# Adjacency times state as seven block products, with the combinations of state blocks on GpSimd

**Profile.** The page is one execution under the profiler, slowest core; times in us unless marked ns, Lnnn a source line. Parts: engine busy times, 40 slices in busy tenths (PEclk is TensorE's granted clock), DMA queues, the critical chain, the costliest instruction groups (busy, mean ns, idle before and its releaser), DMA issues.

```text
span 1441.7 us, 19541 instructions
## 1 busy us (share of the span) xinstructions
PE 1400.0 (97%) x7249; PEld 1173.6 (81%) x7249; DVE 1047.8 (73%) x2087; ACT 715.4 (50%) x1124; POOL 46.5 (3%) x45
## 2 busy tenths in 40 slices
PE   7999999999899999999999999999999999999995
PEld 6998899998778777778777778777778777778774
DVE  5799998889647776667776667786666776544666
ACT  5988677877444444433443444343444333443322
POOL 0000000000000000000000000000000000000000
PEclk9999999999999999999999999999999999999998
DMA  6022111111333223343413232433224252001222
GB/s 219 30 88 89 58 46 59 59 45 60 103 73 88 66 59 79 97 118 81 133 49 81 70 106 71 134 97 80 73 74 117 59 146 59 17 13 30 59 55 63
DMA packets 110271, 111.94 MB, mean 78 GB/s; under 512 B 35936, under 2 KB 98144, under 8 KB 108256
## 3 DMA queue, kind: packets, MB, share of 16 engines
q1 hardware_dynamic: 109248, 109.88, 27.0%
q10 hardware_dynamic: 928, 0.79, 0.2%
HBM read 55.06 MB, written 31.46 MB: 60 GB/s over the span
## 4 chain that ended last, share of the span: by engine, by line
PE 86%; DVE 9%; issue 2%; ACT 2%; POOL 0%; POOLq 0%; DVEq 0%; ACTq 0%
PE upper L1140 28%; PE lower L1122 25%; PE lower L1140 18%; PE upper L396 7%; PE upper L353 3%; PE lower L363 2%; DVE logits L615 2%; DVE logits L609 2%; DVE pT_lo L603 1%; ACT logits L486 1%; PE lower L374 1%; PE lower L448 1%; DVE adjT_hi L592 0%; ACT pT_hi L502 0%; PE upper L334 0%
## 5 line engine op out<-in xcount | busy, mean ns | idle before, releaser
L1122 PE MATMUL lower<-adjT_hi,state_hi 128*128 128x512 f32 x768 | 302.7, 394 | 1.8 <-issue 1.8
L1122 PE MATMUL lower<-adjT_hi,state_lo 128*128 128x512 f32 x768 | 302.7, 394 | 0.0
L1415 DVE SCALAR_TENSOR_TENSOR reset<-reset,adj_rows 128x512 f32<-128x512 f32 x96 | 66.4, 692 | 168.6 <-ACT reset L1277 168.6
L1122 PEld LDWEIGHTS lower<-adjT_hi,state_hi 128*128 128x128 f32 x768 | 143.6, 187 | 37.5 <-issue 2.0
L1122 PEld LDWEIGHTS lower<-adjT_hi,state_lo 128*128 128x128 f32 x768 | 143.6, 187 | 35.5
L1241 ACT ACTIVATE aT_hi<-lower 128x512 fp32r<-128x512 f32 x96 | 57.1, 595 | 209.6 <-PE lower L1122 209.6
L1140 PE MATMUL upper<-aT_lo,gate_hi 128*128 128x512 f32 x384 | 151.8, 395 | 0.0
L1140 PE MATMUL upper<-aT_hi,gate_hi 128*128 128x512 f32 x384 | 151.7, 395 | 0.0
L1140 PE MATMUL upper<-aT_hi,gate_lo 128*128 128x512 f32 x384 | 151.7, 395 | 0.0
L1296 ACT ACTIVATE cand<-lower,bias 128x512 f32<-128x512 f32 x96 | 66.1, 689 | 137.8 <-DVE adj_rows L1434 103.7
L1267 ACT ACTIVATE adj_rows<-upper,bias 128x512 f32<-128x512 f32 x96 | 66.1, 688 | 133.1 <-PE upper L1140 130.4
(11 more groups left out here) (147 smaller groups left out, 3182.7 us busy)
## 6 DMA issues: line engine op xcount, KB each, us to landing
state_rows<-late_rows SPq DMA_DIRECT2D x256, 64.0 KB, 2.0
state_rows<-x_rows SPq DMA_DIRECT2D x8, 1024.0 KB, 7.1
adj_rows<-x_turned_rows SPq DMA_DIRECT2D x64, 128.0 KB, 3.4
x_in<-in_x_dram SPq DMA_DIRECT2D x7, 1024.0 KB, 5.6
x_rows<-x_rows SPq DMA_DIRECT2D x7, 1024.0 KB, 6.6
adj_rows<-late_rows SPq DMA_DIRECT2D x112, 64.0 KB, 2.0
out_dram<-x_rows SPq DMA_DIRECT2D x7, 1024.0 KB, 4.5
mixed_rows<-mixed SPq DMA_DIRECT2D x12, 512.0 KB, 2.6
```

What stands on the lines that cost most here:

```text
L1122: last = nc.tensor.matmul(lower[q][:, :], w, m, start=(i == 0), stop=(i == len(prods) - 1))
L1415: nc.vector.scalar_tensor_tensor(out=reset[:, o, :], in0=reset[:, o, :], scalar=1.0, in1=hT[s][:, o, half(c)], op0=ALU.add, op1=ALU.mult). ...
```

**Starting point.**

- median of 3 runs: 1443.06 us (1442.16 to 1444.53)
- the profiled execution, its own time: 1443.46 us
- its span in the profile: 1441.7 us
- TensorE busy: 1400.0 us (97%)
- Vector engine busy: 1047.8 us (73%)
- ScalarE busy: 715.4 us (50%)
- GpSimd busy: 46.5 us (3%)
- share of the chain that ended last, TensorE: 86%

**Reference program.**

```python
h = x
for _ in range(T):                                  # T = 3
    a_in = jnp.einsum('nm,bmd->bnd', in_mat, h)     # in_mat and out_mat are both adj
    a_out = jnp.einsum('nm,bmd->bnd', out_mat, h)
    av = jnp.concatenate([a_in, a_out], axis=-1)
    z = jax.nn.sigmoid(_lin(av, w3_w, w3_b) + _lin(h, u3_w, u3_b))
    r = jax.nn.sigmoid(_lin(av, w4_w, w4_b) + _lin(h, u3_w, u3_b))
    hv = jnp.tanh(_lin(av, w5_w, w5_b) + _lin(r * h, u5_w, u5_b))
    h = (1.0 - z) * h + z * hv
```

**Patch.** From the second turn on, adjacency times state is made of seven products of half-size blocks (Winograd's form of Strassen's), accumulated in four banks, with partial sums that the Vector engine adds from PSUM and SBUF. The four combinations of adjacency blocks (T1 to T4) are made once by the Vector engine. The four combinations of state blocks (S1 to S4) are made in every turn by GpSimd from the turned rows; ScalarE and the Vector engine split them in high and low parts, as they do with the three plain blocks. All of the U3 products of a turn now come ahead of its W3 products. The scaling of the layer norms moves from the Vector engine to ScalarE. The test of the adjacency for bits beyond the high part is a product and a ScalarE sum in place of a Vector maximum. Some buffers lie over others, and one of the two halves of a state is turned in the following turn.

```diff
+        def bit_product(t):
+            if t < 2:
+                for g in range(2):
+                    dve.wait_ge(stored[g], 32)
+                    dve.wait_ge(x1_turned_ready, 4)
+            else:
+                dve.wait_ge(bits_summed, t - 1)
+            nc.vector.scalar_tensor_tensor(out=bit_products[t % 2], in0=adj_rows[:, t, :], scalar=1.0, in1=adj_rows[:, t, :],
+                                           op0=ALU.subtract, op1=ALU.mult).then_inc(bits_ready, 1)
...
+    SEVEN = ("A11 B11", "S2 T2", "S1 T1", "A12 B21", "S3 T3", "A22 T4", "S4 B22")
...
+        def combine(n, inner):
+            pool.wait_ge(h_lo_ready, parts_ready(n) + len(PLAIN))
+            for which, a_, b_, op in (("S1", "A21", "A22", ALU.add), ("S3", "A21", "A11", ALU.subtract),
+                                      ("S2", "S1", "A11", ALU.subtract), ("S4", "A12", "S2", ALU.subtract)):
+                if which in ("S2", "S4"):
+                    pool.wait_ge(combined, len(COMBINED) * n + COMBINED.index(which))
+                nc.gpsimd.tensor_tensor(fresh(which, inner), fresh(a_, inner), fresh(b_, inner), op).then_inc(combined, 1)
...
+            def seven_products(n):
+                def multiply(which, bank, fresh_bank):
+                    l, r = which.split()
+                    for m in range(GROUP):
+                        for part, v in ((h_hi, 0), (h_lo, 1)):
+                            last = nc.tensor.matmul(lower[bank][:, :], left(part, v, l)[:, m, :], right(r)[:, m, :],
+                                                    start=(fresh_bank and m == 0 and part is h_hi),
+                                                    stop=(m == GROUP - 1 and part is h_lo), skip_group_check=True)
+                    last.then_inc(product_done, 1)
+                pe.wait_ge(h_lo_ready, parts_ready(n))
+                pe.wait_ge(cand_ready, 4 * n - 4 + 1)
+                multiply("A11 B11", 0, True)
+                pe.wait_ge(cand_ready, 4 * n - 4 + 2)
+                pe.wait_ge(mixes_ready, 4)
+                multiply("S2 T2", 1, True)
+                pe.wait_ge(cand_ready, 4 * n - 4 + 3)
+                multiply("S1 T1", 2, True)
+                pe.wait_ge(first_kept, n)
+                multiply("A12 B21", 0, False)
+                pe.wait_ge(sum_ready, summed(n, "U2"))
+                multiply("S3 T3", 1, False)
+                pe.wait_ge(cand_ready, 4 * n - 4 + 4)
+                multiply("A22 T4", 3, True)
+                pe.wait_ge(sum_ready, summed(n, "C22"))
+                multiply("S4 B22", 2, False)
...
+            def update(n):
+                for c in range(HALVES):
+                    for o in range(KC):
+                        q = 2 * c + o
+                        if isinstance(n, int) and n == 0:
+                            pe.wait_ge(shared.mixed_ready, NT * BATCHES)
+                        else:
+                            pe.wait_ge(r_ready, 4 * n - 4 + q + 1)
+                        pe.wait_ge(hT_lo_ready, 4 * n + 2 * c + 2)
+                        gate(upper[q][:, :], weights(U3, o, hT_hi, hT_lo, half(c)), True, False)
+                for c in range(HALVES):
+                    pe.wait_ge(aT_lo_ready, 4 * n + 3 + c)
+                    for o in range(KC):
+                        gate(upper[2 * c + o][:, :], weights(W3, o, aT_hi, aT_lo, half(c)), False, True).then_inc(z_done, 1)
...
+        def rows_hi(n, inner, coming):
+            if n:
+                act.wait_ge(product_done, product(n, SEVEN[-1]))
+            else:
+                act.wait_ge(adj_done, 4)
+            if inner:
+                act.wait_ge(back_loaded, 256 * n)
+            else:
+                act.wait_ge(rows_loaded, 16 * (coming + 1))
+            for which in PLAIN:
+                nc.scalar.activation(laid(left(h_hi, 0, which), inner), fresh(which, inner), ACT.Copy).then_inc(h_hi_ready, 1)
+        def combined_hi(n, inner, parts):
+            for which in parts:
+                act.wait_ge(combined, len(COMBINED) * n + COMBINED.index(which) + 1)
+                nc.scalar.activation(laid(left(h_hi, 0, which), inner), fresh(which, inner), ACT.Copy).then_inc(h_hi_ready, 1)
...
+            if n == 0:
+                neighbours_hi(n, 0)
                 act.wait_ge(hT_loaded[0], 128)
                 for c in range(HALVES):
                     next_state_hi(n, 0, c)
-            for b, q in units:
-                elu_exp(b, q)
-            neighbours_hi(n, 1)
-            if inner:
-                state_hi(n)
-            elif not last:
-                rows_hi(n, coming)
+                neighbours_hi(n, 1)
+            else:
+                part(elu_exp, 0)
+                first_hi(n)
+                sum_high(n, "C22")
+                part(elu_exp, 1)
+                sum_high(n, "C21")
+                sum_high(n, "C12")
+            if not last:
+                rows_hi(n, inner, coming)
+            part(unit_scale, 0)
             update(n, 0)
+            if not last:
+                combined_hi(n, inner, ("S1", "S3"))
             if inner:
                 act.wait_ge(hT_ready, 4 * n)
             elif not last:
@@ -1325,14 +1521,21 @@
             if not last:
                 next_state_hi(n, s, 0)
             update(n, 1)
+            if not last:
+                combined_hi(n, inner, ("S2", "S4"))
             reset_gate(n, 0)
             reset_parts(n, 0)
+            if not last:
+                next_state_hi(n, s, 1)
+            part(unit_scale, 1)
+            if b is not None:
+                result_scale(b)
             reset_gate(n, 1)
             candidate(n, 0)
             reset_parts(n, 1)
             candidate(n, 1)
             if not last:
-                next_state_hi(n, s, 1)
+                keep_first(n + 1)
...
+        def add_first(n):
+            dve.wait_ge(first_kept, n)
+            dve.wait_ge(product_done, product(n, "S2 T2"))
+            nc.vector.tensor_tensor(partial["U2"], lower[1][:, :], first_product, ALU.add).then_inc(sum_ready, 1)
+        def add_third(n):
+            dve.wait_ge(product_done, product(n, "S3 T3"))
+            nc.vector.tensor_tensor(partial["U3"], lower[1][:, :], first_product, ALU.add).then_inc(sum_ready, 1)
+        def add_product(n, which, bank, to, done):
+            dve.wait_ge(product_done, product(n, done))
+            dve.wait_ge(sum_ready, summed(n, to))
+            nc.vector.tensor_tensor(partial[which], lower[bank][:, :], partial[to], ALU.add).then_inc(sum_ready, 1)
+        def first_lo(n):
+            dve.wait_ge(aT_hi_ready, 4 * n + 1)
+            dve.wait_ge(sum_ready, summed(n, "U3"))
+            nc.vector.tensor_tensor(aT_lo[:, 0, half(0)], lower[0][:, :], f32(aT_hi[:, 0, half(0)]),
+                                    ALU.subtract).then_inc(aT_lo_ready, 1)
+        def sum_low(n, which):
+            f, c = int(which[1]) - 1, int(which[2]) - 1
+            dve.wait_ge(aT_hi_ready, 4 * n + ("C22", "C21", "C12").index(which) + 2)
+            nc.vector.tensor_tensor(aT_lo[:, f, half(c)], partial[which], f32(aT_hi[:, f, half(c)]),
+                                    ALU.subtract).then_inc(aT_lo_ready, 1)
+        def parts_lo(n, inner, parts):
+            for which in parts:
+                dve.wait_ge(h_hi_ready, part_ready_at(n, which))
+                nc.vector.tensor_tensor(laid(left(h_lo, 1, which), inner), fresh(which, inner),
+                                        f32(laid(left(h_hi, 0, which), inner)), ALU.subtract).then_inc(h_lo_ready, 1)
+        def mix_adjacency():
+            dve.wait_ge(shared.turned_hi, shared.uses)
+            dve.wait_ge(shared.mixed_ready, NT * BATCHES)
+            T, B = [right(f"T{k + 1}") for k in range(4)], {which: f32(right(which)) for which in ("B11", "B12", "B21", "B22")}
+            nc.vector.tensor_tensor(T[0], B["B12"], B["B11"], ALU.subtract).then_inc(mixes_ready, 1)
+            nc.vector.tensor_tensor(T[2], B["B12"], B["B22"], ALU.subtract).then_inc(mixes_ready, 1)
+            dve.wait_ge(mixes_ready, 1)
+            nc.vector.tensor_tensor(T[1], B["B22"], f32(T[0]), ALU.subtract).then_inc(mixes_ready, 1)
+            dve.wait_ge(mixes_ready, 3)
+            nc.vector.tensor_tensor(T[3], B["B21"], f32(T[1]), ALU.subtract).then_inc(mixes_ready, 1)
...
             if first:
+                neighbours_lo(n, 0)
                 for c in range(HALVES):
                     for o in range(KC):
                         dve.wait_ge(hT_hi_ready, 2 * c + o + 1)
                         nc.vector.tensor_tensor(hT_lo[:, o, half(c)], hT[0][:, o, half(c)], f32(hT_hi[:, o, half(c)]),
                                                 ALU.subtract).then_inc(hT_lo_ready, 1)
-            part(join_parts, 0)
-            part(unit_stats, 0)
+                neighbours_lo(n, 1)
+            else:
+                part(join_parts, 0)
+                turn_state(n - 1, other, 1)
+                add_third(n)
+                first_lo(n)
```

(159 more changed lines are left out.)

124 lines of the change are left out of this document (58 added, 66 removed).

**Estimate beforehand.** The prediction took TensorE, never idle in the gated part, as the bound: 1443 - 43 (removed matmuls) + 19 (waits inside the products) + 6 (next state's parts) + 1 (mixes and bit test) = 1426 us, range 1408 to 1444.

**After the run.** The edit cost 4.3% of the run time.

The kernel got slower: 1505.89 us as the median of four runs (1503.85 to 1507.93), against 1443.22 us for four runs of the kernel before. The ratio is 1.0434, with a 95% interval of 1.0414 to 1.0453. The spans of the two profiled executions differ by 1502.0 - 1441.7 = 60.3 us.

The account below looks back on a forecast made before the run.

Parts of the forecast that it names:

- I take 6 us in all: Making the next state's parts ahead of the reset gate: predicted to cost TensorE 6 us over the whole kernel.
- just in time: Reset parts ahead of the reset gate: on time at 1.4 us a combination; at 2, TensorE waits about 1.2 us a turn.
- Removed matmuls: Adjacency products in 23 turns: 56 matmuls stand for 64, at 0.2315 us each, saving 43 us, all on the path.
- The wait before S4 B22: Last product: ready at 12.2 us into a turn, TensorE free at 11.1; 1.1 us in 12 turns, 0.5 in 11, 19 us.
- 1.3 to 2 were estimated: GpSimd's four state-block combinations, made in series ahead of the reset gate: 1.3 to 2 us each.
- The slower end: GpSimd at 3 us or more a combination: reset gate over 3 us late, another 60 us, about 1480 us; slower 0.10.
- The Vector engine was to gain about 4 us of work a turn: Vector engine, busy 37.3 of 50 us: about 4 us more a turn, eating its 4.58 us wait before the reset gate.
- The start of the gated part: The four mixes of adjacency blocks and the bit test's ScalarE pass: predicted to cost 1 us.

**Why the prediction was wrong.**

**The main cause.** The kernel went from 1443.2 to 1505.9 us. The change costs 62.7 us in six of 24 turns, those in which one batch ends and another takes its place: 52 to 56 us each, where every turn took 43.0 before. Three things that the change brought cause it. The next batch's rows are loaded only when the finished state has come back through the same buffer (without that load the kernel took 1482.4 us in place of 1505.9). The scaling of the finished batch, 4.05 us, stands in ScalarE's order ahead of a tanh that TensorE waits for (back on the Vector engine: 1489.4). And GpSimd makes the four combinations behind the norm work (on the Vector engine: 1494.4). With all three undone the kernel took 1449.4 us and the six turns 43.2 to 45.1 us each: 56.5 us of the 62.7 between the two kernels are gone. That it is still 6.2 us slower than the kernel before, with 43 us of matmuls fewer, is in part the wait of TensorE before the last of the seven products (S4 B22 in the diff), 31.4 us in that run, and 4.3 us each of reset waits and of a later start of the gated part; about 9 us are not accounted for.

**The step that failed: "I take 6 us in all" for everything but the waits inside the products.** The sum was made for one ordinary turn and multiplied. The prediction gave 6 us to the parts of the next state, which GpSimd, ScalarE and the Vector engine make in series ahead of the reset gate. In ordinary turns that term was zero: at 1.43 us a combination the parts were just in time, as it had said. In the six it was 17.9 us of waits for the update tanh and 26.2 us for the reset product. The full diff shows both sources: the load of the next batch's rows moved behind the return of the finished state, with a wait for the residual sum, and the scaling moved to ScalarE between reset work. The prediction named neither.

**No price for the clock.** Behind 12 of these 16 waits TensorE ran at 1.2 GHz in place of 2.4: after a wait of 4.78 us, one of 3.64 and one of 1.92, its matmuls came 0.43 us apart in place of 0.23. Behind one of 2.85 us and three of 1.1 us they did not. The granted clock was 0.87 to 0.94 in the six turns, 1.00 in the same turns with all three undone. In the first of the six it was 0.88 over 55.9 us, which is half speed for 2 x 0.12 x 55.9 = 13 us; the same over all six gives 55 us, and costs half of that, 27 us, as an estimate from clocks read to two digits. So 44 us of waits became 71 us of time, and the six turns' 11 us of saved matmuls and their 2 us of waits before S4 B22 bring it to 62 us. The Trainium skill, "TensorE: Matmul & The Clock Gate", section "What's actually happening", says that this gate depends on how busy TensorE has been and knows only these two rates; the spacing of 0.43 and 0.23 us agrees.

**Removed matmuls: right.** 184 fewer ran, at 0.2315 us each: 43 us, the whole of what the change had to give.

**The wait before S4 B22: the mechanism right, the size short.** 19 us were expected, 25.6 us measured. The Vector engine was to be late with the third sum (U3) through the join of a later batch's norm and the turning of the half state, 1.1 us in 12 turns and 0.5 in the others. It is late: in an ordinary turn U3 starts 1.0 us after its product has landed, directly behind the turning. But the turning also waits for the DMA that empties its buffer, 0.7 us where a join comes before it and 2.0 us where none does, and so TensorE waits 1.2 to 1.3 us in most ordinary turns, with a join or without. Where U3 was on time, at the ends of the six slow turns, 0.35 us of wait was left. With the low part of the first block taken behind C22 and not between U3 and C22, the wait fell to 0.7 us and the kernel took 1495.9 us. So an ordinary turn gained 1.85 us of matmuls, lost 1.3 at this wait, and ended 0.4 us shorter.

**GpSimd: right in duration, wrong in what it costs.** A combination took 1.43 us, and 1.3 to 2 were estimated. The slower end named 3 us or more per combination and about 1480 us (its own terms, 1426 and another 60, give 1486); the time passed both with combinations of half that length. The Vector engine was to gain about 4 us of work a turn; it gained 6 (30.6 to 36.6 us in an ordinary turn), and it is busy as long, 36.8 us, when it makes the four combinations itself.

**The start of the gated part.** 1 us was expected, 2.65 us measured. The test of the adjacency now ends later: TensorE waited 1.9 us for its result, where the kernel before had no wait at that place, and for 3 us behind it the matmuls came 0.21 us apart in place of 0.12.

**What to carry to other kernels.**

Price each kind of turn by itself: a pipeline that gains a little in 18 of 24 turns can lose far more in the other six, and those are the turns whose buffers change hands. When a change lays one buffer over another, write down which load was early because the old one was free, and what stands in the in-order queue behind the engine that will wait for it. Price a wait of TensorE of several microseconds by what the clock takes afterwards too: here 44 us of them came with a loss of about 27 us at the lower clock.

**What the runs showed of the hardware.**

- A GpSimd addition slows the Vector engine beside it. Four additions a turn handed to GpSimd freed nothing of the Vector engine in an ordinary turn (busy 36.62 us without them, 36.79 with them), and 1.2 to 2.8 us in the last four turns, where it had less to do (28.3 to 29.9 against 31.0 to 31.1). A Vector subtraction of 128x512 fp32, 0.69 us alone, took up to 1.78 us while GpSimd worked on SBUF; the same addition took 1.43 us on GpSimd and 0.69 on the Vector engine (four in 2.75 us). The Trainium skill, "SBUF — State Buffer", section "SBUF: two separate sides", says that a Vector instruction with two SBUF inputs and a GpSimd instruction that reads SBUF take a shared port pair in turn, so that one blocks the other. These rows agree: the slowed subtractions have two SBUF inputs, and the excess of 1.09 us is under one GpSimd operation. The Trainium skill, "GPSIMD Engine Reference", section "3.1 Elementwise — side-by-side cycle accounting", gives a ratio of 1.96 for an addition of 2048 elements; here it is 2.07 for 512.
- A wait of TensorE does not by itself tell the clock behind it: matmuls came 0.43 us apart after waits of 1.92 and 2.11 us, and 0.23 us apart after one of 2.85 us and, in an ordinary turn, one of 2.19 us.
- Undoing the late load, the scaling on ScalarE and the combinations on GpSimd one by one gave 23.5, 16.5 and 11.5 us, 51.5 in sum, and together 56.5 us. That the causes meet in the same turns and lower the same clock would explain it; it was not tested by itself.
